# A graph-attention layer: the z3 matmuls in eight groups over two steps, and the softmax's turns one step longer

### What does this kernel compute?

```python
def reference(x, src, dst, edge_attr_64, L0_gnn_W_node, L0_gnn_W_edge, L0_gnn_a):
    ...
        h = (node_features @ W_node.T).reshape(num_nodes, H, HD)
        e = (edge_features @ W_edge.T).reshape(num_edges, H, HD)
        src, tgt = (edge_indices[0], edge_indices[1])
        h_src = h[src]
        h_tgt = h[tgt]
        att_in = jnp.concatenate([h_src, h_tgt, e], axis=-1)
        att = jnp.sum(att_in * a, axis=-1)
        att = jnp.where(att > 0, att, 0.2 * att)
        m = jnp.maximum(jax.ops.segment_max(att, tgt, num_segments=num_nodes), 0.0)
        ex = jnp.exp(att - m[tgt])
        ones = jnp.ones((num_edges,), node_features.dtype)
        deg = jax.ops.segment_sum(ones, tgt, num_segments=num_nodes)
        denom = jax.ops.segment_sum(ex, tgt, num_segments=num_nodes) + (num_edges - deg)[:, None] * jnp.exp(-m)
        w = ex / denom[tgt]
        h_prime = jax.ops.segment_sum(w[:, :, None] * h_src, tgt, num_segments=num_nodes)
        return h_prime.reshape(num_nodes, H * HD)
    edge_index = jnp.stack([src, dst])
    h = jnp.maximum(_layernorm(x, axis=-1), 0.0)
    x = x + _L0_gnn_ref(h, edge_index, edge_attr_64, L0_gnn_W_node, L0_gnn_W_edge, L0_gnn_a)
    return x
```

### What was edited?

The 96 z3 matmuls of a batch stood in one block at the start of TensorE's step 3. They become eight groups of twelve: four in step 3 and four in step 4, before and behind the products, behind the sums, and behind h. The weight's transpose moves from step 0 to step 1, behind the products. The transpose of z_l stays in step 5, but stands behind the products. On VectorE the batch's turns are dealt out anew: normalisation from step 7 to step 0 of the next batch, variances over steps 0 and 1, targets to the end of step 2, advances to steps 3 and 4, the rest of attention from step 4 to step 5, and the maxima to step 6. ScalarE makes the exponentials in step 7 and not in step 6. Weighing, sums, outputs and stores come one step later, and rel_col has five buffers.

```diff
--- before.py
+++ after.py
@@ -361,7 +361,7 @@
     SPAN, REACH = 1024, 512
     SORTED = 100
 
-    MULTIPLIED, HELD, WEIGHED, SUMMED, ADDED, STORED = 2, 3, 17, 18, 19, 20
+    MULTIPLIED, HELD, WEIGHED, SUMMED, ADDED, STORED = 2, 3, 18, 19, 20, 21
     AHEAD = 3
     XS, XN, HR, MR, OR, ER, SH, RB, NL = 5, 24, 16, 16, 4, 5, 3, 3, 8
     assert UH == P and D == P and 2 * K == P and N == E and STEPS * GU == ROUNDS * C and SHIFT < BETWEEN
@@ -436,7 +436,7 @@
         same = sb("same", [C, 2, P + 1])
         below = sb("below", [C, P])
         idx = sb("idx", [P, 3, BU], i32)
-        rel_col = sb("rel_col", [P, 4, BU])
+        rel_col = sb("rel_col", [P, 5, BU])
 
 
         short_of = sb("short_of", [C, 2])
@@ -800,7 +800,7 @@
                     nc.vector.tensor_copy(idx[:, r % 3, :], bank[:, 0:BU]).then_inc(idx_ready, 1)
                 elif n == 1:
                     dve.wait_ge(rel_turned, r + 1)
-                    nc.vector.tensor_copy(rel_col[:, r % 4, :], bank[:, BU:2 * BU]).then_inc(relcol_ready, 1)
+                    nc.vector.tensor_copy(rel_col[:, r % 5, :], bank[:, BU:2 * BU]).then_inc(relcol_ready, 1)
                 elif n == 2 and r < LAST:
                     nc.vector.tensor_reduce(reach[0:1, slot, :], bank[0:1, 2 * BU:3 * BU].rearrange("p (g u) -> p g u", g=GB),
                                             axis=AX.X, op=ALU.min).then_inc(columns_read, 1)
@@ -1010,7 +1010,7 @@
                 if s == 0:
                     dve.wait_ge(iota_ready, 1)
                 nc.vector.tensor_tensor(mask[:, s % SH, :, :], iota_ps.unsqueeze(1).broadcast_to([P, GU, P]),
-                                        rel_col[:, r % 4, us].unsqueeze(2).broadcast_to([P, GU, P]), ALU.is_equal)
+                                        rel_col[:, r % 5, us].unsqueeze(2).broadcast_to([P, GU, P]), ALU.is_equal)
 
             def weigh(s):
                 r, us = part(s)
@@ -1148,38 +1148,36 @@
 
                 def small(n):
 
-                    if closing and g == 0:
-                        variances(c, n)
-                    if closing and g == 1 and n < 3:
-                        variances(c, 8 + n)
-                    if g == 1 and n == 3 and 0 <= b - 2 < ROUNDS:
+                    if g == 0 and n < 7 and 0 <= b - 2 < ROUNDS:
+                        normalise(b - 2, n)
+                    if closing and g == 0 and n >= 4:
+                        variances(c, n - 4)
+                    if turning and g == 1 and n < 4:
+                        columns(r, n)
+                    if closing and g == 1 and n >= 1:
+                        variances(c, n + 3)
+                    if turning and g == 2 and n < 2:
+                        columns(r, n + 4)
+                    if advancing and g == 2 and n == 2:
+                        row_advance(r, 0)
+                    if g == 2 and n == 3 and 0 <= b - 2 < ROUNDS:
                         weight_columns(b - 2)
-                    if turning and g == 1 and n >= 4:
-                        columns(r, n - 4)
-                    if closing and g == 2 and n < 5:
-                        targets(c, n)
-                    if turning and g == 2 and 5 <= n < 7:
-                        columns(r, n - 1)
-                    if advancing and g == 2 and n == 7:
-                        row_advance(r, 0)
-                    if closing and g == 3 and n < 2:
-                        segments(c, n)
-                    if advancing and g == 3 and 2 <= n < 4:
-                        row_advance(r, n - 1)
+                    if closing and g == 2 and n >= 3:
+                        targets(c, n - 3)
+                    if advancing and g == 3 and n in (0, 1, 4, 6, 7):
+                        advance(r, (0, 1, 4, 6, 7).index(n))
+                    if closing and g == 3 and 2 <= n < 4:
+                        segments(c, n - 2)
                     if closing and g == 3 and n == 5:
                         attention(c, 0)
-                    if closing and g == 4 and n < 3:
-                        attention(c, n + 1)
-                    if advancing and g == 4 and n >= 3:
-                        advance(r, n - 3)
-                    if advancing and g == 5 and n == 0:
+                    if advancing and g == 4 and n == 0:
                         advance(r, 5)
-                    if closing and g == 5 and n >= 6:
-                        maxima(c, n - 6)
-                    if closing and g == 6 and n < 2:
-                        maxima(c, n + 2)
-                    if closing and g == 7 and n < 7:
-                        normalise(c, n)
+                    if advancing and g == 4 and 1 <= n < 3:
+                        row_advance(r, n)
+                    if closing and g == 5 and 3 <= n < 6:
+                        attention(c, n - 2)
+                    if closing and g == 6 and n >= 4:
+                        maxima(c, n - 4)
                     if t == 1 and n >= 4:
                         arrive(1, n - 4)
                     if t == 3 and n < 6:
@@ -1275,7 +1273,7 @@
                     nc.scalar.copy(rnT[:, s % SH, :, :], p_node[:, :, :]).then_inc(node_T_sb, 1)
                 if within(t):
                     relu_sources(t)
-                if t % GB == 6 and 0 <= t // GB - 1 < ROUNDS:
+                if t % GB == 7 and 0 <= t // GB - 1 < ROUNDS:
                     exponentials(t // GB - 1)
                 if within(t):
                     relu_nodes(t)
@@ -1373,9 +1371,6 @@
             def step(t):
                 b, g = t // GB, t % GB
                 c, r = b - 1, b + 1
-                if g == 0 and 0 <= b - 2 < ROUNDS:
-                    pe.wait_ge(wrow_ready, b - 1)
-                    nc.tensor.transpose(pw_c[:, b % 2, :, :].rearrange("p u h -> p (u h)"), wrow[:, :], ident[:, :]).then_inc(w_T, 1)
                 if g == 0 and 2 <= r < ROUNDS:
                     turn_sources(r)
                     turn_destinations(r)
@@ -1388,26 +1383,42 @@
                     pe.wait_ge(wrong_ready, 1)
                     pe.wait_ge(advance_steps, 8)
                     nc.tensor.matmul(flat_out[0:1, 0:1], wrong[:, :], ones[:, 0:1], start=True, stop=True).then_inc(wrong_summed, 1)
-                if g == 3 and 0 <= c < ROUNDS:
-                    pe.wait_ge(tgt3_ready, c + 1)
-                    if 2 <= r < LAST - 1:
-                        spread_taken(r)
-                    pe.wait_ge(maskT_ready, GB * (c + 1))
-                    for u in range(BU):
-                        for k in range(3):
-                            last = nc.tensor.matmul(p_z3[:, c % 2, u, :], maskT[:, (GB * c + u // GU) % MR, u % GU, :], tgt3[:, k, u, :],
-                                                    start=k == 0, stop=k == 2)
-                    last.then_inc(z3_done, 1)
+                def z3_part(k):
+
+                    if g in (3, 4) and 0 <= c < ROUNDS:
+                        if g == 3 and k == 0:
+                            pe.wait_ge(tgt3_ready, c + 1)
+                            pe.wait_ge(maskT_ready, GB * (c + 1))
+                            if 2 <= r < LAST - 1:
+                                pe.wait_ge(taken_read, r + 1)
+                        first_unit = (g - 3) * BU // 2 + k * GU
+                        for u in range(first_unit, first_unit + GU):
+                            for j in range(3):
+                                last = nc.tensor.matmul(p_z3[:, c % 2, u, :], maskT[:, (GB * c + u // GU) % MR, u % GU, :],
+                                                        tgt3[:, j, u, :], start=j == 0, stop=j == 2)
+                        if u == BU - 1:
+                            last.then_inc(z3_done, 1)
+
+                z3_part(0)
+                if within(t - MULTIPLIED):
+                    products(t - MULTIPLIED)
+                z3_part(1)
+                if g == 1 and 0 <= b - 2 < ROUNDS:
+                    pe.wait_ge(wrow_ready, b - 1)
+                    pe.wait_ge(columns_read, min(r + 1, ROUNDS))
+                    nc.tensor.transpose(pw_c[:, b % 2, :, :].rearrange("p u h -> p (u h)"), wrow[:, :], ident[:, :]).then_inc(w_T, 1)
                 if g == 5 and 0 <= c < ROUNDS:
                     pe.wait_ge(z_ready, c + 1)
-                    if 2 <= r < LAST - 1:
-                        pe.wait_ge(taken_read, r + 1)
                     nc.tensor.transpose(pz_T[:, c % 2, :], z_l[:, :, :].rearrange("p u h -> p (u h)"), ident[:, :]).then_inc(z_T, 1)
-                if within(t - MULTIPLIED):
-                    products(t - MULTIPLIED)
                 if within(t - SUMMED):
                     sums(t - SUMMED)
+                z3_part(2)
                 bank_of_h(t)
+                z3_part(3)
+                if g == 2 and 2 <= r < LAST - 1:
+                    if c >= 0:
+                        pe.wait_ge(tgt_steps, 4 * c + 1)
+                    spread_taken(r)
                 if within(t):
                     transposes(t)
```

### What did one profiled run look like?

One profiled execution on the slowest core, in us unless ns is written; L12 is line 12 of the kernel. 1 busy time (PEld: TensorE's weight loads), 2 busy tenths in 40 slices (PEclk: granted clock), 3 DMA queues, 4 the chain that ended last, 5 costly groups with the idle time before them and its releaser, 6 DMA issues.

```text
span 705.2 us, 19953 instructions
## 1 busy us (share of the span) xinstructions
PE 601.4 (85%) x5703; PEld 582.4 (83%) x5703; DVE 541.7 (77%) x1779; ACT 475.2 (67%) x1373; POOL 458.1 (65%) x488
## 2 busy tenths in 40 slices
PE   0149599898998999999999898699998999999964
PEld 0139498797998989999899898698998989999953
DVE  2335365677978889797998979769889797897996
ACT  0049489676876787876879768567797676987400
POOL 0477777777777777777777777747777677671000
PEclk9999778799899999998989989888999888999979
DMA  1378666578788778787888877768888777785233
GB/s 45 83 168 190 140 163 134 144 186 178 189 204 172 199 173 207 203 177 189 200 179 205 170 189 199 176 171 195 188 211 181 204 208 192 198 212 162 68 98 97
DMA packets 210240, 120.70 MB, mean 171 GB/s; under 512 B 79328, under 2 KB 195716, under 8 KB 210116
## 3 DMA queue, kind: packets, MB, share of 16 engines
q1 hardware_dynamic: 193986, 89.25, 49.2%
q0 software_dynamic: 15232, 29.85, 20.7%
q10 hardware_dynamic: 914, 0.33, 0.2%
HBM read 89.61 MB, written 29.95 MB: 170 GB/s over the span
## 4 chain that ended last, share of the span: by engine, by line
PE 42%; SPq 14%; DVE 13%; issue 11%; DMA 11%; ACT 5%; POOL 3%; DVEq 0%; ACTq 0%; POOLq 0%
PE p_out L1325 9%; PE p_h L1335 9%; PE p_att L1358 7%; SPq L618 5%; PE p_node L1370 4%; DMA first_edge_scratch<-first_i 4%; PE p_src L1365 4%; PE p_att L1398 3%; PE p_att L1354 3%; DMA dst_win<-padded_dst_scratch,first_i 3%; POOL xs L757 2%; DVE o L1004 2%; ACT rs L1240 2%; PE p_h L1342 2%; DMA hs<-in_dst_dram 2%
## 5 line engine op out<-in xcount | busy, mean ns | idle before, releaser
L757 POOL DMA_INDIRECT xs<-in_x_dram,idx x448 | 432.0, 964 | 154.8 <-issue 147.1
L1240 ACT ACTIVATE rs<-xs,negmean 128x128 f32<-128x128 f32 x448 | 145.2, 414 | 74.0 <-DVE negmean L998 73.9
L1325 PE MATMUL p_out<-v,mask 128*128 128x128 f32 x824 | 134.9, 314 | 27.9 <-DVE o L1004 17.2
L1247 ACT ACTIVATE rn<-xn,negmean 128x128 f32<-128x128 f32 x448 | 143.0, 402 | 0.0
L1335 PE MATMUL p_h<-w_h,rsT 128*128 128x132 f32 x896 | 141.5, 309 | 0.0
L1325 PEld LDWEIGHTS p_out<-v,mask 128*128 128x128 f32 x824 | 115.5, 217 | 31.4 <-DVE o L1004 18.7
L1264 ACT COPY hs<-p_h 128x528 f32<-128x528 f32 x112 | 67.0, 598 | 109.0 <-PE p_h L1335 94.3
L1335 PEld LDWEIGHTS p_h<-w_h,rsT 128*128 128x128 f32 x896 | 130.4, 221 | 0.0
L1358 PE MATMUL p_att<-w_tgt,rnT 128*128 128x4 f32 x896 | 123.3, 261 | 1.3 <-issue 1.3
L1358 PEld LDWEIGHTS p_att<-w_tgt,rnT 128*128 128x128 f32 x896 | 116.8, 203 | 1.3 <-issue 1.3
L978 DVE BATCH_NORM_STATS2 moments<-xs 128x6 f32<-128x256 f32 x224 | 92.2, 417 | 22.5 <-DMA xs<-in_x_dram,idx 22.5
(11 more groups left out here) (152 smaller groups left out, 611.3 us busy)
## 6 DMA issues: line engine op xcount, KB each, us to landing
xn<-in_x_dram SPq DMA_DIRECT2D x104, 256.0 KB
out_dram<-o SPq DMA_DIRECT2D x104, 256.0 KB
ef<-in_edge_attr_dram SPq DMA_DIRECT2D x448, 32.0 KB
rel_row<-relative_node_scratch SPq DMA_DIRECT2D x56, 256.0 KB
xs<-in_x_dram,idx POOLq DMA_INDIRECT x448
xn<-in_x_dram SPq DMA_DIRECT2D x8, 176.0 KB
out_dram<-o SPq DMA_DIRECT2D x8, 176.0 KB
same_as_before_scratch<-same SPq DMA_DIRECT2D x14, 64.5 KB
```

Source lines behind the costliest of these rows:

```text
L757: gp.indirect_dma_start(out=xs[:, s % XS, i, :], out_offset=None, in_=x, in_offset=bass.IndirectOffsetOnAxis(ap=idx[:, r % 3, u:u + 1], ax ...
L1240: last = nc.scalar.activation(rs[:, s % SH, i, :], xs[:, s % XS, i, :], ACT.Relu, bias=negmean[:, s % SH, i // 2, 0, i % 2:i % 2 + 1])
L1247: last = nc.scalar.activation(rn[:, s % SH, i, :], xn[:, s % XN, i, :], ACT.Relu, bias=negmean[:, s % SH, i // 2, 1, i % 2:i % 2 + 1])
L1325: last = nc.tensor.matmul(bank_of_sums(s)[:, i, :], mask[:, s % SH, i, :], v[:, s % SH, i, :], start=True, stop=True)
```

### What were the times without the change?

| what | value |
|---|---|
| median of 3 runs | 708.17 us (706.88 to 711.08) |
| the profiled execution's own time | 706.91 us |
| its span in the trace | 705.2 us |
| TensorE matmul busy | 601.4 us (85%) |
| VectorE busy | 541.7 us (77%) |
| ScalarE busy | 475.2 us (67%) |
| GpSimd busy | 458.1 us (65%) |
| granted TensorE clock, mean of the span | 0.901 of full speed |
| DMA | 120.70 MB, mean 171 GB/s |

### What was predicted before the run?

TensorE and VectorE were taken to bound the kernel together. Twelve batches of 1.7 + 1.4 us make 37 us, three quarters kept as 28; with 2 us of tail, 708 - 28 + 2 = 682 us, range 664 to 699.

### What happened to the run time?

New time over old: 1.0202, so slower.

The changed kernel takes 720.08 us, the median of 4 runs (715.57 to 725.55), beside 707.52 us for the kernel before (706.63 to 711.08): a ratio of 1.0202, with a 95% interval of 1.0140 to 1.0263. It is 12.6 us slower. The profiled execution took 715.57 us, the fastest of the four, and its span is 713.9 us, 8.7 us above the one before.

What follows compares the result with a forecast made beforehand.

Steps and rivals of the forecast that it cites:

- The clock behind z3: TensorE's sums and h matmuls behind the z3 block: with eight small groups the clock stays up, giving back 1.7 us a batch.
- VectorE's wait for ex: VectorE's normalising operations move one step later, so its 16.3 us of waiting for ex mostly goes, 1.4 us a batch.
- Adding up waits, and keeping three quarters: Twelve full batches of 1.7 + 1.4 = 3.1 us make 37 us, of which 28 us is kept as gain.
- The tail: At the end of the kernel, the longer pipeline adds one step of three VectorE operations of 0.68 us, about 2 us.
- The way to the other side: On TensorE, narrow matmuls still lower the clock and later z_l holds it about 1 us a batch: 712 us; slower 0.09.

### Why was the prediction wrong?

A gain of 26 us was forecast, 682 us; the change costs 12.6 us, 720.08 us for 707.52 us. The main cause of the loss is the longer pipeline together with the new turns (the later places of the softmax's operations on VectorE and ScalarE, and of the transposes and spreads on TensorE that go with them), not the split of z3 into eight groups. With z3 back in one block and all else of the change kept, the kernel took 717.6 us, 1.0198 times the kernel before, as the change itself does (1.0202). With the longer pipeline alone, put into the kernel before, it took 1.0094 times, about half of the loss. The rest is put down to the new turns by subtraction; no kernel with them alone was run. The place of the loss that the traces show is the tail, behind the last batch's statistics: 58.2 us for 50.7 us, 7.4 of the 8.7 us between the two traces. The six kernels with the new turns that were run, the changed one among them, all have a tail of 56.2 to 59.0 us; three with the old turns and the old length have 50.7 to 51.3 us, and the longer pipeline alone has 52.5 us.

**The clock behind z3, forecast to stay up: this step failed.** The prediction priced the slow sums and h behind the block at 1.7 us a batch and let that come back. The times do show it: 1.14 us for the sums at full clock and 2.06 us at the lower, 1.2 GHz, and 1.07 and 1.74 us for h, so 1.6 us. But the clock falls behind the small groups too, in 7 of 11 batches, and in three of these once behind step 3 and once behind step 4. TensorE need not stand idle for it: from 363.70 to 367.60 us in the kernel before it was busy for all 3.90 us, with matmuls of 4 to 8 columns, and the granted clock went from 0.97 in this stretch to 0.53 in the next 3.40 us. Further slow sums stand away from z3 in both kernels, as those of 2.08 us behind a wait of 1.50 us at 488.0 us before and behind one of 3.05 us at 500.4 us after. The granted clock of the middle is 0.90 before and after, so the lower clock held for about 100 us in both. The term measured nothing, and the split itself neither gained nor cost: with z3 in one block the changed kernel takes as long (1.0198 and 1.0202). The Trainium skill, in TensorE: Matmul & The Clock Gate, Part 1, says that the clock has two states and follows how busy the array has been lately. The trace agrees on the two states: in two-microsecond stretches around these groups the granted clock goes from 0.50 up to 1.00, with values between where a stretch holds both.

**VectorE's wait for ex, forecast to go and to give 1.4 us a batch: the wait went, but its term was not a gain.** It fell from 16.3 to 3.7 us. The sum left out that the change lets z3 end at the end of step 4 while VectorE needs it for z_a early in step 5, in front of negmean. VectorE waits 45.8 us there, where it waited 7.4 us before, and 17.1 us for the spread of taken, which it now reads early in step 3. Over the middle VectorE's idle time was 75.7 us before and 81.6 us after (487.88 - 412.15, 489.95 - 408.33).

**Adding up waits, and keeping three quarters: this step failed.** The forecast took the two terms as independent of the rest. With attention and the transpose of z_l placed later and taken spread earlier, the two new waits fell from 62.9 to 25.1 us, but the wait for an earlier output's store grew from 22.3 to 44.7 us and that for the sums from 3.5 to 13.5 us, and the middle was 486.0 us. In the two kernels and eight variations of them that have a readable trace the middle lies between 483 and 495 us. Nor does the clock order them: the longest, 495.2 us with a quarter of the changed kernel's gathers taken from GpSimd, has the highest clock, 0.92. None of three reliefs of one resource moved the kernel before far: a quarter of GpSimd's gathers less returned 1.0%, an estimated 24 us less of z3 on TensorE (one matmul for three) returned 1.4%, and 10.5 MB less on the DMA queues returned 0.4%, with an interval that reaches nothing.

The Trainium skill, in Perfetto Trace Analysis, Identifying the Most-Contended Engine, says to optimize first the engine with the highest occupancy, and to judge TensorE by its weight loads rather than by its matmuls. By the weight loads, 83% of the span, that is TensorE here, and z3's cut returned most of the three, yet only 9.5 of about 24 us; so this case agrees with the choice and not with a full return.

**The tail, forecast at 2 us: mis-sized.** It measured 7.4 us. One step of three VectorE operations of 0.68 us is right for the longer pipeline alone, whose tail grew by 1.8 us. The rest of the change adds 5.6 us: four more operations of the normalisation of the batch before the last, so that all seven stand in the tail (about 0.8 us of VectorE's work, 46.66 us for 45.86 us with the longer pipeline alone), and about 4.9 us of standing (58.15 - 46.66 against 52.50 - 45.86). The changed kernel's tail in the timeline:

```profile
670.70 0.75 PE L1397 MATMUL p_att<-tgt,maskT 128*128 128x4 bf16 x24 [1.90 <-DVE tgt L1062]
...
673.91 2.05 PE L1323 MATMUL p_src<-v,mask 128*128 128x128 f32 x8
...
676.67 0.29 DVE L1074 TENSOR_TENSOR z_a<-z_src,p_att 128x128 f32<-128x128 f32 x1 [1.79 <-issue]
...
678.61 0.48 PE L1412 MATMUL p_att<-ident,z_l 128*128 128x128 f32 x1 [2.03 <-DVE z_l L1081]
...
680.83 0.69 DVE L1004 TENSOR_TENSOR o<-p_out,xn 128x512 f32<-128x512 f32 x1 [1.68 <-PE p_out L1323]
```

VectorE is the busy engine of the tail: in the kernel before it is busy for 44.15 of 50.72 us. Here it stands for 1.79 us in front of z_a, and for 1.68 us in front of an output whose sums follow the transpose of z_l, for which TensorE had stood 2.03 us. TensorE also stands 1.90 us in front of z3 for the last operation on tgt, which the new turns put at the end of step 2; in the kernel before that wait is 0.6 us, and it doesn't wait for z_l there. The clock of the tail fell from 0.87 to 0.79, but neither it nor the groups of z3 carry the tail: with z3 in one block the clock of the tail is 0.86, TensorE waits 1.9 us for tgt and 2.2 us for z_l, and the tail is 57.6 us. With attention and the transpose of z_l placed later, TensorE's wait for z_l is gone and the tail is 56.2 us. That the standing comes from the new places of the turns is read from the traces; a kernel with the old turns in the tail alone was not run.

**The way to the other side** was named with 712 us: narrow matmuls that still lower the clock, and TensorE held about 1 us a batch by z_l. Both came, the second with 7.4 us in 12 waits, 0.6 us each. The 10 us of gain that it kept did not.

Open: the longer pipeline alone costs 6.6 us by its ratio (0.0094 x 707), and its tail explains 1.8 us of it. In its one trace, 6.0 us longer than that of the kernel before, another 2.4 us lie between the last batch's first negmean and its last (37.4 us for 35.0 us), and 0.8 to 0.9 us each in the start and the middle; why is not shown. The change's runs, too, spread from 715.6 to 725.6 us, and only the fastest has a trace. What holds the middle at 44 us a batch is open as well, beyond that no single relief moved it by more than a few microseconds. One candidate was not tried: SyncE issues loads and stores in one order, and VectorE's waits for stores come with a late issue (the last section); no kernel with stores issued earlier, or with more than four output buffers, was run.

### What carries over to other kernels?

A wait that is removed from a kernel whose engines are all at 74 to 94% in a stretch is not time saved: the next limit takes it up, so price a gain by what else would end the same wait, and by a run that takes the work away. Splitting a block of narrow matmuls over two steps can call up the lower clock twice; read the granted clock over the whole stretch and not behind the one block. A pipeline that is made a step longer pays where it drains, and here elsewhere too (1.8 of 6.6 us lay in the drain): list which turns and waits fall into the tail, where little covers them, and run the longer pipeline by itself.

### What did the runs show of the hardware?

GpSimd's gathers are issued one each 1.25 us (median), of which 0.944 us is shown as busy and 0.30 us stands in the profile as "issue". If that gap belongs to each gather, the 376 issues of the kernel before fill 470 of the 488 us of the middle, though the profile shows GpSimd busy for 361 us of it. Yet with three gathers for four, the others moved to ScalarE's queue, the middle changed by 1%: an engine that is almost always occupied need not be the one that sets the pace.

A wait for a store need not be a slow store. The output at 499.63 us in the changed kernel takes over the buffer of the output made at 474.63 us, four steps earlier, and waits for its store:

```profile
474.63 0.68 DVE L1004 TENSOR_TENSOR o<-p_out,xn 128x512 f32<-128x512 f32 x1
...
493.12 0.42 SPq L709 DMA_DIRECT2D out_dram<-o  x1
...
499.63 0.69 DVE L1004 TENSOR_TENSOR o<-p_out,xn 128x512 f32<-128x512 f32 x1 [3.35 <-DMA out_dram<-o]
```

The store was issued 18.5 us after VectorE began its output, and 6.5 us before the wait ended. In all 18 such waits of the changed kernel the store was issued 15 to 20 us after its output, and 2.5 to 6.5 us before the wait ended: most of the time passed ahead of the issue.
